# An 8-row transformer stack on one core: the turn between its two parts rebuilt, the loop of the local layers unrolled, and three orders inside their step changed

## The diff under test

- First part: a new piece takes the mean and variance of a row as soon as its block e is added (VectorE, f_stats), and a new piece takes its power (GpSimd, f_rstd). The local layers' start on VectorE only normalizes, row by row, and the first shifted copy is staged once row 0 is normalized.
- The tiles of Wqkv and Wo of the local layers now hold weights of the first part as well (the MLP of block c, block a), and layer 0's Wqkv and Wo are loaded at the end of the first part, when those are no longer read, by the queue of SyncE. Before, they were loaded in the turn.
- Local layers: the loop of 8 steps is gone, all 48 steps are written out. On VectorE the pieces w1 3 and w1 4 (the function halves) come ahead of ln_stats, norm 3 comes ahead of it too, and ln_apply moves from behind norm 3 to behind top (0, 0). On GpSimd, rotate 6, rotate 7 and rope come ahead of ln_rstd.

```diff
@@ first_layers
-        ("c_coef1", -3), ("c_m4", -3), ("c_dot2", -3), ("e_mask", -4), ("e_u", -5), ("c_coef2", -3), ("c_m5", -3), ("c_m6", -3), ("c_dot3", -3),
+        ("c_coef1", -3), ("c_m4", -3), ("c_dot2", -3), ("e_mask", -4), ("e_u", -5), ("f_stats", -5), ("c_coef2", -3), ("c_m5", -3), ("c_m6", -3),
...
+        ("f_rstd", -6),
...
-        a_w = sb("a_w", [P, 4, KC, D])
+        a_w = shared.w_o[:, :, :].rearrange("p (w k) d -> p w k d", w=4)
         gate_w = sb("gate_w", [P, 3 * KC, 36])
         gate_b = sb("gate_b", [36, 1])
         out_gain = sb("out_gain", [P, D])
         c_wq = sb("c_wq", [P, KC, 2 * H4 * DH])
         c_keys = sb("c_keys", [P, 2, 2, NK])
-        c_wg, c_wu = sb("c_wg", [P, KC, INTER]), sb("c_wu", [P, KC, INTER])
-        c_wd = sb("c_wd", [P, MC, D])
+        ffn = shared.w_qkv[:, :, :].rearrange("p k n -> p (k n)")
+        c_wg, c_wu = (ffn[:, i * KC * INTER:(i + 1) * KC * INTER].rearrange("p (k n) -> p k n", k=KC) for i in range(2))
+        c_wd = ffn[:, 2 * KC * INTER:2 * KC * INTER + MC * D].rearrange("p (c d) -> p c d", c=MC)
...
+            sp.wait_ge(ps_full, Slot("a_y", BATCH - 1).full)
+            shared.load_o(sp, 0)
+            sp.wait_ge(ps_full, max(Slot(f"c_m{i}", BATCH - 1).full for i in range(MC)))
+            sp.wait_ge(m_used[0], BATCH)
+            sp.wait_ge(m_used[1], BATCH)
+            shared.load_qk(sp, 0)
+            shared.load_v(sp, 0)
...
+            def f_rstd(n):
+                pool.wait_ge(measured, n + 1)
+                pool.tensor_tensor(shared.rstd[:, n, :], shared.var_eps[:, n, :], minus_half[:, 0:TILES], ALU.pow).then_inc(shared.entry_ready, 1)
...
+            def f_stats(n):
+                s = Slot("e_u", n)
+                dve.wait_ge(s.taken, s.after)
+                for t in range(TILES):
+                    last = V.bn_stats(f_bn[:, t, :], xall[:, n, t, :])
+                chain.link(last)
+                for t in range(TILES):
+                    last = V.bn_aggr(shared.mv[:, n, t, :], f_bn[:, t, :])
+                chain.link(last)
+                V.tensor_scalar(shared.var_eps[:, n, :], shared.mv[:, n, :, 1], 1e-5, None, ALU.add).then_inc(measured, 1)
...
@@ local_layers
-        ("top", (3, 1), -1), ("qk_turn", 4, 0), ("w1", 2, -3), ("norm", 2, -1), ("ln_stats", 0, -2), ("norm", 3, -1), ("ln_apply", 0, -2),
-        ("w1", 3, -3), ("w1", 4, -3), ("w1", 5, -3), ("turn", (2, 0), -1), ("top", (0, 0), 0), ("top", (0, 1), 0), ("gates", 0, -3), ("rotate", 0, 1),
+        ("top", (3, 1), -1), ("qk_turn", 4, 0), ("w1", 2, -3), ("norm", 2, -1), ("norm", 3, -1), ("w1", 3, -3), ("w1", 4, -3), ("ln_stats", 0, -2),
+        ("w1", 5, -3), ("turn", (2, 0), -1), ("top", (0, 0), 0), ("ln_apply", 0, -2), ("top", (0, 1), 0), ("gates", 0, -3), ("rotate", 0, 1),
...
-        ("rotate", 3, 0), ("rotate", 4, 0), ("rotate", 5, 0), ("ln_rstd", 0, -2), ("rope", 0, 1), ("rotate", 6, 0), ("rotate", 7, 0),
+        ("rotate", 3, 0), ("rotate", 4, 0), ("rotate", 5, 0), ("rotate", 6, 0), ("rotate", 7, 0), ("rope", 0, 1), ("ln_rstd", 0, -2),
...
-        w_qkv = sb("w_qkv", [P, KC, 3 * INNER])
-        w_o = sb("w_o", [P, INNER // P, D])
+        w_qkv, w_o = shared.w_qkv, shared.w_o
...
+                if first:
+                    sp.wait_ge(entry_done, row + 1)
+                    apart(sp, passed)
...
-            load_qk(0)
-            load_v(0)
+            load_gain(0)
             sp.wait_ge(consts_set, 2)
-            sp.wait_ge(entry_done, 1)
             stage_attn(0, 0, True)
-            load_o(0)
             load_1(0)
...
-            for n in range(-FIRST, LOOP_FROM):
-                step(n, n % 2)
-            with eng.Fori(0, LOOPS) as i:
-                for j in range(LOOP):
-                    step(i * LOOP + (LOOP_FROM + j), j % 2)
-            for n in range(LOOP_FROM + LOOPS * LOOP, STEPS + LAST):
+            for n in range(-FIRST, STEPS + LAST):
...
-                pool.memset(all_half[:, :], -0.5).then_inc(pool_init, 1)
                 pool.memset(shut[:, :, :], 0.0).then_inc(pool_init, 1)
-                pool.wait_ge(pool_init, 1)
-                pool.wait_ge(entry_stats, 1)
-                pool.tensor_tensor(all_rstd[:, :], all_var[:, :], all_half[:, :], ALU.pow).then_inc(entry_rstd, 1)
...
-                tiles_in = xall[:, :, :, :].rearrange("p b t d -> p (b t) d")
-                tiles_out = stream[:, :, :, :].rearrange("p b t d -> p (b t) d")
-                for i in range(ALLT):
-                    last = nc.vector.bn_stats(all_bn[:, i, :], tiles_in[:, i, :])
-                last.then_inc(dve_entry, 1)
-                dve.wait_ge(dve_entry, 1)
-                for i in range(ALLT):
-                    last = nc.vector.bn_aggr(all_mv[:, i, :], all_bn[:, i, :])
-                last.then_inc(dve_entry, 1)
-                dve.wait_ge(dve_entry, 2)
-                nc.vector.tensor_scalar(all_var[:, :], all_mv[:, :, 1], 1e-5, None, ALU.add).then_inc(entry_stats, 1)
-                dve.wait_ge(entry_rstd, 1)
-                for i in range(ALLT):
-                    last = nc.vector.tensor_scalar(tiles_out[:, i, :], tiles_in[:, i, :], all_mv[:, i, 0:1], all_rstd[:, i:i + 1],
-                                                   ALU.subtract, ALU.mult)
-                last.then_inc(entry_done, 1)
-                dve.wait_ge(entry_done, 1)
+                for row in range(BATCH):
+                    dve.wait_ge(shared.entry_ready, row + 1)
+                    for t in range(TILES):
+                        last = nc.vector.tensor_scalar(stream[:, row, t, :], xall[:, row, t, :], shared.mv[:, row, t, 0:1], shared.rstd[:, row, t:t + 1],
+                                                       ALU.subtract, ALU.mult)
+                    last.then_inc(entry_done, 1)
+                dve.wait_ge(entry_done, BATCH)
...
@@ module
+    def load_qk(self, sp, l):
+        n = self.w_qkv.shape[2] // 3
+        for k in range(KC):
+            sp.dma_start(self.w_qkv[:, k, 0:2 * n], self.dram["L1_ffn_Wqkv"][l, k * P:(k + 1) * P, 0:2 * n]).then_inc(self.wqk_loaded, 16)
+
+    def load_v(self, sp, l):
+        n = self.w_qkv.shape[2] // 3
+        for k in range(KC):
+            sp.dma_start(self.w_qkv[:, k, 2 * n:3 * n], self.dram["L1_ffn_Wqkv"][l, k * P:(k + 1) * P, 2 * n:3 * n]).then_inc(self.wv_loaded, 16)
+
+    def load_o(self, sp, l):
+        sp.dma_start(self.w_o[:, :, :], self.dram["L1_ffn_Wo"][l].rearrange("(c p) n -> p c n", p=P)).then_inc(self.wo_loaded, 16)
...
```

More of the change, by code:

```diff
@@ L8 @@
 from contextlib import ExitStack
+from dataclasses import dataclass
 import concourse.bass as bass
@@ L39, in apart, with first_layers @@
     eng.sem_inc(passed, 1)
-def first_layers(nc, xall, x_loaded, ident, ident_bf, dram):
+def first_layers(nc, xall, x_loaded, ident, ident_bf, shared, dram):
     H4, DH = 4, 64
@@ L147, in first_layers @@
         norm_bufs = {s: (sb("bn_" + s, [P, TILES, 6]), sb("mv_" + s, [P, TILES, 2]), sb("var_eps_" + s, [P, TILES]), sb("rstd_" + s, [P, TILES])) for s in "abcde"}
+        f_bn = sb("f_bn", [P, TILES, 6])
         hT_ad, q_ad, k_ad, v_ad = (sb(x + "_ad", [P, 2, 256]) for x in ("hT", "q", "k", "v"))
@@ L226, in first_layers @@
         e_pooled, e_masked, e_topped, e_exped, e_normed = sem("e_pooled"), sem("e_masked"), sem("e_topped"), sem("e_exped"), sem("e_normed")
+        measured = sem("measured")
         act_step, dve_step = sem("act_step"), sem("dve_step")
@@ L370, in _ @@
             do["b_root"] = b_root
+            def f_rstd(n):
+                pool.wait_ge(measured, n + 1)
+                pool.tensor_tensor(shared.rstd[:, n, :], shared.var_eps[:, n, :], minus_half[:, 0:TILES], ALU.pow).then_inc(shared.entry_ready, 1)
+            do["f_rstd"] = f_rstd
             start(pool)
@@ L1113, in _ @@
             do.update({s + "_norm": norm_of(s, readers) for s, readers in (("a", "a_hT d_hT"), ("b", "b_hT e_hT"), ("d", "a_hT d_hT"), ("e", "b_hT e_hT"))})
+            def f_stats(n):
[8 more added lines that the diff above has]
+                V.tensor_scalar(shared.var_eps[:, n, :], shared.mv[:, n, :, 1], 1e-5, None, ALU.add).then_inc(measured, 1)
+            do["f_stats"] = f_stats
             apply_c = norm_of("c", "c_hT")
@@ L1141, in _, with local_layers @@
             dve.wait_ge(s.taken, s.after)
-def local_layers(nc, xall, ident, ident_bf, passed, dram, layers, out_dram):
+def local_layers(nc, xall, ident, ident_bf, passed, shared, dram, layers, out_dram):
     H, DH = 16, 64
@@ L1199, in local_layers @@
     PJ_EVENTS = [(what, k) for what, k, _ in ORDER["tensor"] if what in ("project", "w1")]
[L1200 to L1203, removed]
+    assert len(TP_EVENTS) % 2 == 0 and len(PJ_EVENTS) % 2 == 0 and BATCH % 2 == 0
     ctx = ExitStack()
@@ L1226, in local_layers @@
         stream = sb("stream", [P, BATCH, TILES, D])
[L1227 to L1232, removed]
         xs = sb("xs", [P, TILES, D])
@@ L1274, in local_layers @@
```

(62 more changed lines are left out.)

## The program it belongs to

```python
x = x + L0_attn(layernorm(x))              # a
x = x + L0_xattn(layernorm(x), ctx)        # b: mLSTM cell
x = x + L0_ffn(layernorm(x))               # c: product-key experts (rows gathered) + gated MLP
x = x + L1_attn(layernorm(x))              # d
x = x + L1_xattn(layernorm(x), ctx, mask)  # e
x = x + L1_ffn(layernorm(x))
# L1_ffn: 6 layers, 16 heads of 64, window 64
for i in range(6):
    h = shift_tokens(x)                    # second half of the channels one position later
    q, k, v = split(h @ Wqkv[i])           # 256 -> 3 x 1024
    q = l2norm(q) * q_scale[i]; k = l2norm(k) * k_scale[i]
    q = q*cos*scale + rotate_half(q)*sin*scale;  k = k*cos/scale + rotate_half(k)*sin/scale
    x = softmax(8 * q @ k.T, own and earlier window) @ v @ Wo[i] + x
    h = shift_tokens(x)
    hn = (h - mean) / sqrt(var + 1e-5) * g[i] + b[i]
    a, gate = split(hn @ W1[i] + b1[i])    # 256 -> 2 x 682
    x = a * gelu(gate) @ W2[i] + b2[i] + x
```

## Baseline

| | before |
|---|---|
| median of three runs | 4306.43 us |
| the profiled execution, its own time | 4305.56 us |
| its span | 4303.6 us |
| TensorE matmuls (PE) busy | 3902.0 us, 91% |
| VectorE (DVE) busy | 2894.1 us, 67% |
| ScalarE (ACT) busy | 2278.2 us, 53% |
| GpSimd (POOL) busy | 2268.3 us, 53% |
| mean granted TensorE clock | 0.953 |

### Its profile

One profiled execution on the slowest core, in us unless ns is written; L12 is line 12 of the kernel. 1 busy time (PEld: TensorE's weight loads), 2 busy tenths in 40 slices (PEclk: granted clock), 3 DMA queues, 4 the chain that ended last, 5 costly groups with the idle time before them and its releaser, 6 DMA issues. The chain is left out here.

```text
span 4303.6 us, 81290 instructions
## 1 busy us (share of the span) xinstructions
PE 3902.0 (91%) x25848; PEld 2840.7 (66%) x25848; DVE 2894.1 (67%) x9138; ACT 2278.2 (53%) x6540; POOL 2268.3 (53%) x2084
## 2 busy tenths in 40 slices
PE   7789989887578999999999999999999999999995
PEld 5667777666346666666666666666666666666664
DVE  4576777655367777767767677766776777777762
ACT  2333333332156666656666666665666566666651
POOL 1565555556175555546556555555655655555540
PEclk8899999988799999999999999999999999999998
DMA  3775565667200000100100001010010001010000
GB/s 116 158 165 139 134 135 135 131 146 158 71 6 11 11 29 19 32 19 9 42 21 27 12 11 38 20 32 9 9 42 18 30 11 41 17 31 11 8 4 25
DMA packets 137427, 224.20 MB, mean 52 GB/s; under 512 B 24656, under 2 KB 98320, under 8 KB 135440
## 3 DMA queue, kind: packets, MB, share of 16 engines
q0 software_dynamic: 40960, 134.25, 14.1%
q1 hardware_dynamic: 96016, 84.41, 6.2%
HBM read 191.39 MB, written 2.10 MB: 45 GB/s over the span
## 5 line engine op out<-in xcount | busy, mean ns | idle before, releaser
L1549 PE MATMUL pj<-l_w_qkv,l_xT 128*128 128x512 f32 x2304 | 1074.1, 603 | 18.6 <-issue 12.6
L1494 POOL TENSOR_TENSOR l_qk_rot<-l_qk_cos,l_qk_sin 128x512 f32<-128x512 f32 x384 | 558.0, 1453 | 411.0 <-DVE l_qk_sin L1814 364.4
L364 POOL DMA_INDIRECT f_rows<-in_emb,f_expert x512 | 514.1, 1004 | 414.1 <-DVE f_expert L1009 227.2
L1549 PEld LDWEIGHTS pj<-l_w_qkv,l_xT 128*128 128x128 f32 x2304 | 418.5, 194 | 404.9 <-issue 389.8
L1629 PE MATMUL pj<-l_xnT,l_w 128*128 128x256 f32 x2112 | 518.8, 391 | 117.9 <-DVE l_hT L1857 108.6
L1709 ACT ACTIVATE l_probs<-l_probs,l_low 128x128 f32<-128x128 f32 x1536 | 593.8, 390 | 2.5 <-DVE l_low L1832 0.7
L1475 POOL TENSOR_TENSOR l_rstd<-l_var_eps,l_minus_half 128x2 f32<-128x2 f32 x48 | 33.4, 696 | 941.8 <-DVE l_var_eps L1788 941.8
L1629 PEld LDWEIGHTS pj<-l_xnT,l_w 128*128 128x128 f32 x2112 | 384.1, 191 | 192.9 <-DVE l_hT L1857 120.0
L1806 DVE TENSOR_REDUCE l_ss<-l_qk_sq 128x8 f32<-128x512 f32 x384 | 261.5, 681 | 366.9 <-ACT l_qk_sq L1696 201.9
L1675 ACT ACTIVATE l_qk_raw<-pj 128x512 f32<-128x512 f32 x384 | 227.3, 592 | 464.7 <-PE pj L1549 450.5
L1832 DVE CUSTOM_DVE_ANT_0 l_probs<-sc,l_shut,l_r_q 128x128 f32<-128x128 f32 x1536 | 437.4, 345 | 51.8 <-PE tp L1588 43.1
(11 more groups left out here) (312 smaller groups left out, 7415.9 us busy)
## 6 DMA issues: line engine op xcount, KB each, us to landing
l_w_qkv<-in_L_ffn_Wqkv SPq DMA_DIRECT2D x12, 1024.0 KB, 6.1
l_w<-in_ff_w SPq DMA_DIRECT2D x6, 1408.0 KB, 6.9
f_rows<-in_emb,f_expert POOLq DMA_INDIRECT x512, 5.8
l_w_qkv<-in_L_ffn_Wqkv SPq DMA_DIRECT2D x12, 512.0 KB, 4.7
l_xs<-l_stream SPq DMA_DIRECT2D x48, 128.0 KB
l_w_o<-in_L_ffn_Wo SPq DMA_DIRECT2D x6, 1024.0 KB, 5.4
l_xf<-l_stream SPq DMA_DIRECT2D x48, 128.0 KB
l_xs<-l_stream SPq DMA_DIRECT2D x48, 127.0 KB
```

The source lines that it names most:

```text
L364: pool.indirect_dma_start(rows[:, j % RH, k, :], None, dram["emb"], bass.IndirectOffsetOnAxis(ap=expert[:, n % 2, at:at + 1], axis=0)).the ...
L1494: pool.tensor_tensor(qk_rot[:, i % ROTS, :], qk_cos[:, b, :], qk_sin[:, b, :], ALU.add).then_inc(rotated if s == 0 else pool_front, 1)
L1549: last = pe.matmul(pj[b][:, :], xT[:, k, t * P:(t + 1) * P], w_qkv[:, k, s * INNER + c * 512:s * INNER + (c + 1) * 512], start=(k == 0), s ...
```

## On the chip

Change in run time: -3.7%.

| | before | after |
|---|---|---|
| median | 4305.8 us (4299.49 to 4312.36, 6 runs) | 4147.6 us (4143.37 to 4155.44, 6 runs) |
| ratio | | 0.9632 (95% interval 0.9620 to 0.9643) |
| profiled execution, its span | 4305.56, 4303.6 us | 4147.12, 4145.4 us |
| TensorE (PE) busy | 3902.0 us, 91% | 3867.1 us, 93% |
| VectorE (DVE), GpSimd (POOL) busy | 2894.1, 2268.3 us | 2822.4, 2244.3 us |

The account below looks back on a forecast made before the run. TensorE was taken as the limit in the local layers. Pause -95, loop -12 and turn -12 us sum to -119 us, to 4187; with a few us kept for new stalls the forecast was 4192 us, range 4155 to 4245.

Parts of the forecast that it names:

- the pause of TensorE: Local layers: nearly all of a 2.1 us wait per step at a w1 matmul goes, in about 45 of 48 steps, -95 us.
- VectorE's list, the mechanism: Local layers: emptying w1 3 and w1 4 before VectorE's ln_stats wait for the shifted copy (4.4 us a step) frees TensorE.
- off the path: Local layers: GpSimd's order costs nothing; the power's 18.7 us wait a step has room for two rotations and rope tables.
- The way to the other side: Late power makes ln_apply hold up VectorE; TensorE waits 2.9 us more a step, giving back 139 us: 4331 us; slower 0.04.
- The mean clock of 0.99: Local layers: TensorE taken as the limit, busy 1923.5 of 2000 us at a granted clock of 0.99.
- 45 steps at 2.1 us: Local layers: nearly all of the 2.1 us pause goes in about 45 of 48 steps, -95 us.
- The loop: -12 forecast: Local layers' loop end: TensorE issue gaps of about 3 us each; unrolling removes some five, -12 us.
- five returns: Local layers' loop: unrolling takes away some five issue gaps of about 3 us on TensorE, -12 us.
- The turn: -12 forecast: Between the parts: first transpose some 15 us earlier, perhaps 18; about 5 given back, -12 us.
- the earlier loads: Turn: the copy no longer shares DMA engines with Wqkv, so the transpose may start perhaps 18 us earlier, not 15.
- 5 us for all of this: Turn: last row's statistics (1.5 us) and power, and Wqkv loads against the last gathers, give back about 5 us.

## Afterwards

### Why the prediction was right about the direction and 44 us short

The main cause first: the time fell because two lists were reordered together, VectorE's and GpSimd's. With both new lists alone in the kernel before, its loop and its turn as they were, the time went from 4293.85 to 4143.57 us, 150 us, where the whole change went from 4305.8 to 4147.6 us, 158 us. Neither list does it alone: VectorE's new list alone gave 4288.31 us. The changed kernel took 4284.14 us with GpSimd's old list and 4270.64 us with VectorE's old list, beside 4291.15 us of the kernel before.

The term that failed is the one for the pause of TensorE: -95 us forecast, about -149 us found. It priced the pause by its idle time alone, and it put the new order of GpSimd's list at nothing. That the total came within 44 us is in part luck: the turn missed by 21 us the other way.

**VectorE's list, the mechanism: right as far as it went.** The prediction said that TensorE pauses 2.1 us a step at a matmul of the first feed-forward projection (w1), since VectorE stands in the layernorm's statistics waiting for a copy, and that the pause goes when w1 3 and w1 4, two pieces of VectorE that empty banks of this projection, come ahead. It is gone from the trace, and with VectorE's old list put back, 1.9 us a step return at the same instruction. But without GpSimd's new list a pause as long comes at another instruction, which the prediction did not see.

**GpSimd's list, "off the path": wrong.** The prediction read the 18.7 us for which GpSimd waited ahead of its power as slack that the two rotations and the rope tables fit into, and gave the move no price. There was slack in front of the power, but what stood behind the power had little. VectorE's new list computes the statistics some 3 us later in the step; GpSimd's old list then does the two rotations that much later, VectorE's next rotation waits 2.0 us for them, and TensorE pauses 2.0 us at a transpose of the probabilities. With both lists, the rotations are done before the statistics come, and the 42 steps fall to TensorE's own time. It was luck that the sum came out no worse for this error: both lists were in the change. A change of VectorE's list alone would have been forecast at -95 us and gives -5.5. The way to the other side that the prediction named, a power so late that VectorE's last piece of the layernorm, ln_apply, has to wait for it, did not come about: the power still waited 6.3 us a step for its statistics, and VectorE never waited for the power.

**The size of the pause: too small.** The prediction took 2.1 us a step, the idle time only. Both lists together are worth 2.96 us a step ((2656.7 - 2532.2) / 42). TensorE also needed less busy time for the same matmuls: 2555.8 us before, 2519.7 with the two lists alone, 2513.6 after the whole change. Its granted clock shows most of why: in these 42 steps, 65 us in 18 stretches stood at the lower of the two levels, 1.2 instead of 2.4 GHz, before, 10 us in 3 stretches with the lists alone, and nothing after. Half of 65 us is 32 of the 42 us. Most of the other 10 us lie at the ends of the pauses, by an estimate from the trace: the first matmul behind each of the 42 pauses is 0.10 us longer than its like (0.48 instead of 0.38 us), and the last 0.16 us of the one ahead are not covered by a next matmul (0.38 us long, where the next starts after 0.22), together 42 times 0.26 or 11 us. One step seen closely, with the pause and what follows it, before (top) and after (below):

```profile
2699.66 1.37 PE L1629 MATMUL pj<-l_xnT,l_w 128*128 128x256 f32 x4 [2.20 <-DVE l_hT L1857]
...
2701.82 0.70 PE L1603 MATMUL o_ps<-l_pT,l_v 128*64 128x128 f32 x4
...
2702.51 0.85 PE L1603 MATMUL o_ps<-l_pT,l_v 128*64 128x64 f32 x8
```

```profile
2691.70 0.44 PE L1607 MATMUL o_ps<-l_pT,l_v 128*64 128x128 f32 x4
...
2692.09 0.51 PE L1607 MATMUL o_ps<-l_pT,l_v 128*64 128x64 f32 x8
```

Behind the pause of 2.2 us the same four matmuls take 0.70 instead of 0.44 us. The Trainium skill (TensorE: Matmul & The Clock Gate, Part 1: The HAM clock gate) says that this clock has two levels and falls when the engine has lately been less busy; the trace agrees: of the 18 stretches 15 begin within 1.5 us of the end of such a pause and 3 at a return of the loop, and with pauses and loop gone there is none. Not every pause brings one: there are 42. The mean clock of 0.99 in the busy times from 2000 to 4000 us, which the prediction quoted, was this loss, 26 us of 2000 us there, and was read as full speed.

**The stretches outside full flow: counted too low.** The steps that fill the pipeline took 9 us less and those that empty it 15 us less. The prediction had 45 steps at 2.1 us for all 48.

**The loop: -12 forecast, -19 measured in the trace.** With the loop put back, each of four returns made its step 3.2 to 5.4 us longer, and TensorE stood idle for 3.1 us of it on average (12.6 / 4). Another 6 us in all were longer busy time, 5 of them half of three stretches at the lower clock. The prediction took the visible gap for the whole cost. It also counted five returns, where there are four, as the last pass leaves the loop without one; its -12 us is what four gaps of 3 us make, five would be 15. The branch that closes the loop took TensorE's sequencer 4.0 to 4.6 us in each return and 0.08 us in the last pass, and the other engines 0.04 to 0.07 us. The Trainium skill (Advanced Engine Details and Errata, Control Flow Timing) gives 0.1 us for a compare-and-branch; the trace agrees for the other engines and for the last pass, and has some forty times that for TensorE's returns. What the branch waits for was not isolated; that it is the code of the loop's head fits the seven packets of the DMA queues for instructions that start in the 6 us behind each return, and not behind the last pass. Written-out code brought nothing else: inside the loop the steps took 59.85 us as well.

**The turn: -12 forecast, the first transpose came 9 us later.** The 16 us of statistics, power and normalizing did leave the path, but two things took their place. The copy gained nothing from the earlier loads: from its first DMA to the transpose it took 9.7 us before and 10.0 us after. In the kernel before, Wqkv had landed at 1147.9 us and the copy began at 1151.8, so the two shared nothing.
- GpSimd ends the first part with a drain of 8.66 us. Before, it began at 1103.1 us and was over 22 us before the last add, hidden. Now the last row's power is GpSimd's last piece, and the drain comes behind it, from 1149.0 to 1157.7 us, and the second part waits for it. With that one power moved behind the barrier between the two parts, the way from the last add to the first transpose fell from 22.9 to 13.8 us.
- The first part became longer, by 12.8 us between the two traces. The size is uncertain: its last add ends at 1113.2, 1120.1 and 1134.9 us in the three traced kernels with the old turn and between 1131.1 and 1147.7 us in the five with the new one. 8 of the 12.8 us lie in one step. From the expert block's add of the last row but one to that of the last row, the three traced kernels with the old turn took 94.7, 94.7 and 98.5 us, and the five with the new one 101.6 to 108.0 us. The two kernels that differ by the turn alone (both with the two new lists and the loop; traced on two chips) show it, 105.0 against 94.7 us, the new turn on top:

```profile
980.82 0.69 DVE L1074 TENSOR_TENSOR x_all<-facc,x_all 128x512 f32<-128x512 f32 x1 [0.26 <-DVE f_mT L1064]
...
1085.82 0.69 DVE L1074 TENSOR_TENSOR x_all<-facc,x_all 128x512 f32<-128x512 f32 x1 [6.12 <-PE facc L596]
```

```profile
974.97 0.69 DVE L1055 TENSOR_TENSOR x_all<-facc,x_all 128x512 f32<-128x512 f32 x1 [0.26 <-DVE f_mT L1045]
...
1069.66 0.69 DVE L1055 TENSOR_TENSOR x_all<-facc,x_all 128x512 f32<-128x512 f32 x1 [3.56 <-PE facc L577]
```

In this step lie the loads of Wqkv and Wo that came out of the turn, and the gathers of the last row; in the changed kernel:

```profile
1010.08 0.47 SPq L1899 DMA_DIRECT2D w_o<-in_L_ffn_Wo  x1
1051.09 0.82 SPq L1891 DMA_DIRECT2D w_qkv<-in_L_ffn_Wqkv  x2
1051.94 1.75 SPq L1896 DMA_DIRECT2D w_qkv<-in_L_ffn_Wqkv  x2
```

The loads do hold up the gathers: in the changed kernel the queue of the gathers moves 1.95 MB in the 10 us ahead of 1050 us and 0.93 MB in the 10 us behind, when Wqkv's load starts. The last eight gathers of the last row take 8.6 us from issue to landing (median), against 4.3 us in the kernel before. How much of the 8 us this makes was not isolated by a run of its own; the new statistics on VectorE lie in the same steps. The prediction had 5 us for all of this. In the whole time the new turn is worth nothing that was measured: with both lists and the loop, the old turn gave a ratio of 0.9658 (0.9641 to 0.9676) and the new one 0.9664 (0.9645 to 0.9683).

The sum, forecast and found in us in the two traces: lists -95 against about -149 (124 in the 42 steps and 24 in filling and emptying, which the two lists alone show as well, with 219.2 and 240.4 us), loop -12 against -19, turn -12 against +9.

### What to carry to other kernels

When a piece of an in-order list is moved later, look at the lists of the other engines for what is queued behind its consumer: the wait in front of an instruction is its own slack, not that of what stands behind it, and two lists may have to move together before either gives anything. Price a regular pause of TensorE by comparing its busy time for the same matmuls as well as by its idle time; here the pause cost 2.96 us where 2.1 us were idle, and a mean granted clock of 0.99 was already the sign. Keep the last work of GpSimd before a block's end early enough for its drain to be hidden; here the drain took 9 us behind a part with gathers.

### What was not expected of the hardware

- GpSimd's drain at the end of the first part, in which it issues 512 gathers, took 8.65 to 9.47 us in all eight traces. The one at the end of the second part, where it issues none, took 0.8 us.
- Pauses of about 2 us in each 62 to 64 us step, in an engine that is otherwise always busy, came with 15 to 23 stretches at the lower clock in 42 steps, against none without them. Where only the loop's four returns paused it, for some 3 us each, there were 3.
- The branch at the end of the hardware loop took TensorE's sequencer 3.5 to 4.6 us in each of the sixteen returns (four traces), and the sequencers of VectorE, ScalarE and GpSimd 0.04 to 0.07 us.
